# DLRM tower on one core: columns of the grams turned two at a time instead of singly

## The diff under test

`S` is laid out so that two columns of one duo lie side by side, and one transpose turns both (128 columns of weights in place of 64). The turned columns then fill 128 partitions, one column of the two in each half, and `U` has 192 rows in each of two sides in place of 384 on 64 partitions. C steps per duo go from 7 to 4, transposes in them from 26 to 13. A duo has two split steps in place of three: the first turns 128 rows of both sides at once (4 transposes of 128x128, giving two of the three blocks of `Zp`), the second turns the 64 rows left, per sample a transpose for the low side and an ordinary matmul with the identity for the high side. ScalarE's rounding and VectorE's subtraction follow these two steps, the first over 512 columns, the second over 256. The rows of `W_top1` are put in the new order on the host. A wait for weights moves from half 4 to half 3.

```diff
-    COLUMNS = [range(c, min(c + 4, F)) for c in range(1, F, 4)]
-    BLOCKS = [range(1, 3), range(3, 5)] + COLUMNS[1:]
+    TWOS = (F - 1) // 2
+    COLUMNS = [range(t, min(t + 4, TWOS)) for t in range(0, TWOS, 4)]
+    BLOCKS = [range(0, 1), range(1, 2)] + [range(t, min(t + 2, TWOS)) for t in range(2, TWOS, 2)]
...
-        rows_so_far += len(block) * block[-1]
-    assert rows_so_far == PAIRS
+        rows_so_far += len(block) * (2 + 2 * block[-1])
+    assert 2 * rows_so_far == PAIRS
...
-        return [("split", d, kp) for kp in range(KP)]
+        return [("split", d, i) for i in range(2)]
...
-        S = sb("S", [P, F - 1, 2, DUO_J], f32)
+        S = sb("S", [P, 2, F - 1, DUO_J], f32)
-        U = sb("U", [P, GROUP, PAIRS], f32)
+        U = sb("U", [P, GROUP, PAIRS // 2], f32)
...
-                for i, c in enumerate(COLUMNS[b]):
-                    turned = nc.tensor.transpose(bank[0:DUO_J, i * P:i * P + MT], S[0:MT, c - 1, d % 2, :],
-                                                 ident[0:MT, 0:MT])
+                for i, t in enumerate(COLUMNS[b]):
+                    two = S[0:MT, d % 2, 2 * t:2 * t + 2, :].rearrange("p f j -> p (f j)")
+                    turned = nc.tensor.transpose(bank[:, i * P:i * P + MT], two, ident[0:MT, 0:MT])
...
                 for v in range(GROUP):
-                    turned = nc.tensor.transpose(bank[:, v * DUO_J:(v + 1) * DUO_J],
-                                                 U[0:DUO_J, v, kp * P:(kp + 1) * P], ident[0:DUO_J, 0:DUO_J])
+                    if i == 0:
+                        turned = nc.tensor.transpose(bank[:, v * P:(v + 1) * P], U[:, v, 0:P], ident[:, :])
+                        continue
+                    low, high, samples = slice(0, DUO_J), slice(DUO_J, P), slice(v * DUO_J, (v + 1) * DUO_J)
+                    nc.tensor.transpose(bank[low, samples], U[low, v, P:PAIRS // 2], ident[low, low])
+                    turned = nc.tensor.matmul(bank[high, samples], U[high, v, P:PAIRS // 2], ident[high, high],
+                                              start=True, stop=True)
...
-                            wait_out(pe, ("split", d, kp))
+                            wait_out(pe, ("split", d, kp // 2))
...
-                if h == 4:
+                if h == 3:
                     pe.wait_ge(weights_in, 16 * 4)
...
-                n, high, base = len(block), block[-1], block_base[block]
+                n, high, base = len(block), 2 + 2 * block[-1], block_base[block]
                 at = block[0] - COLUMNS[b][0]
-                turned = bank[0:DUO_J, at * P:(at + n) * P].rearrange(
-                    "p (c h f s) -> p h s f c", c=n, h=2, s=PAIR)[:, :, :, 0:high]
-                rows = U[0:DUO_J, :, base:base + n * high].rearrange("p (h s) (f c) -> p h s f c", h=2, c=n)
+                turned = bank[:, at * P:(at + n) * P].rearrange(
+                    "p (t h f s) -> p h s t f", t=n, h=2, s=PAIR)[:, :, :, :, 0:high]
+                rows = U[:, :, base:base + n * high].rearrange("p (h s) (t f) -> p h s t f", h=2, t=n)
...
-                nc.scalar.copy(Zp_hi[:, kp, :], pairs_as_rows(d, kp)).then_inc(Zp_hi_ready, 1)
+                nc.scalar.copy(rows_of(Zp_hi, i), pairs_as_rows(d, i)).then_inc(Zp_hi_ready, 1)
...
-                split = nc.vector.tensor_tensor(Zp_lo[:, kp, :], pairs_as_rows(d, kp),
-                                                Zp_hi[:, kp, :].bitcast(f32), ALU.subtract)
+                split = nc.vector.tensor_tensor(rows_of(Zp_lo, i), pairs_as_rows(d, i),
+                                                rows_of(Zp_hi, i).bitcast(f32), ALU.subtract)
```

More of the change, by code:

```diff
@@ L215, in dlrm_program @@
         raw_ET = ET[:, ET_RING - 1].rearrange("p j h f s -> p (j h f s)")
-        raw_S, raw_w2 = S[:, :, :, :].rearrange("p f a j -> p (f a j)"), w2[:, :, :].rearrange("p k n -> p (k n)")
+        raw_S, raw_w2 = S[:, :, :, :].rearrange("p a f j -> p (a f j)"), w2[:, :, :].rearrange("p k n -> p (k n)")
         raw_places = [(raw_ET, 0), (raw_ET, 1), (raw_ET, 2), (ZH, 0), (ZH, 1),
@@ L413, in turn_columns, with turn_pairs @@
                 bank, full = wait_empty(pe, ("C", d, b))
-                for i, c in enumerate(COLUMNS[b]):
-                    turned = nc.tensor.transpose(bank[0:DUO_J, i * P:i * P + MT], S[0:MT, c - 1, d % 2, :],
-                                                 ident[0:MT, 0:MT])
+                for i, t in enumerate(COLUMNS[b]):
+                    two = S[0:MT, d % 2, 2 * t:2 * t + 2, :].rearrange("p f j -> p (f j)")
+                    turned = nc.tensor.transpose(bank[:, i * P:i * P + MT], two, ident[0:MT, 0:MT])
                 turned.then_inc(full, 1)
-            def turn_pairs(d, kp):
-                if kp == 0:
+            def turn_pairs(d, i):
+                if i == 0:
                     last = {}
@@ L426, in turn_pairs @@
                         pe.wait_ge(bank_out[bank], count)
-                bank, full = wait_empty(pe, ("split", d, kp))
+                bank, full = wait_empty(pe, ("split", d, i))
                 for v in range(GROUP):
-                    turned = nc.tensor.transpose(bank[:, v * DUO_J:(v + 1) * DUO_J],
-                                                 U[0:DUO_J, v, kp * P:(kp + 1) * P], ident[0:DUO_J, 0:DUO_J])
+                    if i == 0:
+                        turned = nc.tensor.transpose(bank[:, v * P:(v + 1) * P], U[:, v, 0:P], ident[:, :])
[4 more added lines that the diff above has]
+                                              start=True, stop=True)
                 turned.then_inc(full, 1)
@@ L489, in gram_rows @@
         def gram_rows(d, i):
-            return S[0:MT, :, d % 2, i * G_SIZE:(i + 1) * G_SIZE]
+            return S[0:MT, d % 2, :, i * G_SIZE:(i + 1) * G_SIZE]
         def on_scalar(b):
@@ L499, in empty_columns, with pairs_as_rows, rows_of @@
                     continue
-                n, high, base = len(block), block[-1], block_base[block]
+                n, high, base = len(block), 2 + 2 * block[-1], block_base[block]
                 at = block[0] - COLUMNS[b][0]
-                turned = bank[0:DUO_J, at * P:(at + n) * P].rearrange(
-                    "p (c h f s) -> p h s f c", c=n, h=2, s=PAIR)[:, :, :, 0:high]
-                rows = U[0:DUO_J, :, base:base + n * high].rearrange("p (h s) (f c) -> p h s f c", h=2, c=n)
+                turned = bank[:, at * P:(at + n) * P].rearrange(
+                    "p (t h f s) -> p h s t f", t=n, h=2, s=PAIR)[:, :, :, :, 0:high]
+                rows = U[:, :, base:base + n * high].rearrange("p (h s) (t f) -> p h s t f", h=2, t=n)
                 copied = nc.scalar.copy(rows, turned) if eng is nc.scalar else nc.vector.tensor_copy(rows, turned)
             copied.then_inc(emptied, 1)
-        def pairs_as_rows(d, kp):
-            return psB[PLACE["split", d, kp][0]][:, 0:DUO]
+        def pairs_as_rows(d, i):
+            bank = psB[PLACE["split", d, i][0]]
+            if i == 0:
+                return bank[:, :].rearrange("p (v k j) -> p k v j", v=GROUP, k=2)
+            return bank[:, 0:DUO].rearrange("p (k v j) -> p k v j", k=1, v=GROUP)
+        def rows_of(split, i):
+            return split[:, 0:2 if i == 0 else KP].rearrange("p k (v j) -> p k v j", v=GROUP)[:, 2 * i:]
         def empty_part(eng, d, p):
@@ L575, in empty_gram_first, with round_pairs @@
                 nc.scalar.copy(gram_rows(d, i), gram_samples(g, 0)).then_inc(G_first[g % 2], 1)
-            def round_pairs(d, kp):
-                wait_full(act, ("split", d, kp))
-                if kp == 0 and d:
+            def round_pairs(d, i):
+                wait_full(act, ("split", d, i))
+                if i == 0 and d:
                     wait_full(act, ("part", d - 1, M1 - 1))
-                nc.scalar.copy(Zp_hi[:, kp, :], pairs_as_rows(d, kp)).then_inc(Zp_hi_ready, 1)
+                nc.scalar.copy(rows_of(Zp_hi, i), pairs_as_rows(d, i)).then_inc(Zp_hi_ready, 1)
             def load_Zd(d):
@@ L655, in empty_gram, with split_pairs @@
                 nc.vector.copy_predicated(gram_rows(d, i), mine, gram_samples(g, 1)).then_inc(G_out[g % 2], 1)
-            def split_pairs(d, kp):
-                dve.wait_ge(Zp_hi_ready, KP * d + kp + 1)
-                split = nc.vector.tensor_tensor(Zp_lo[:, kp, :], pairs_as_rows(d, kp),
-                                                Zp_hi[:, kp, :].bitcast(f32), ALU.subtract)
-                split.then_inc(bank_out[PLACE["split", d, kp][0]], 1)
+            def split_pairs(d, i):
+                dve.wait_ge(Zp_hi_ready, 2 * d + i + 1)
+                split = nc.vector.tensor_tensor(rows_of(Zp_lo, i), pairs_as_rows(d, i),
+                                                rows_of(Zp_hi, i).bitcast(f32), ALU.subtract)
+                split.then_inc(bank_out[PLACE["split", d, i][0]], 1)
             for psum in psG:
@@ L727 @@
     W1 = x["W_top1"]
-    blocks = [(1, 3), (3, 5)] + [(c, min(c + 4, F)) for c in range(5, F, 4)]
-    rows = []
+    twos = (F - 1) // 2
```

(13 more changed lines are left out.)

## The program it belongs to

```python
e = jnp.stack([tbl_0[ids[:, 0]], ..., tbl_25[ids[:, 25]]], axis=1)       # (2048, 26, 128)
combined = jnp.concatenate([dense_output[:, None, :], e], axis=1)         # (2048, 27, 128)
interactions = jnp.einsum('bfd,bgd->bfg', combined, combined)             # a 27x27 gram per sample
iu, ju = jnp.triu_indices(27, k=1)
z = jnp.concatenate([dense_output, interactions[:, iu, ju]], axis=1)      # 128 + 351 columns
h = jnp.concatenate([z, dense_output], axis=1)                            # 607 columns
h = jnp.maximum(h @ W_top1 + b_top1, 0.0)                                 # 512
h = jnp.maximum(h @ W_top2 + b_top2, 0.0)                                 # 256
y = h @ W_top3                                                            # (2048, 1)
```

## Where the time went without the edit

| | before |
|---|---|
| median of 3 runs | 390.98 us (383.17 to 391.92) |
| the profiled execution's own time | 388.16 us |
| its span in the trace | 386.4 us |
| PE (TensorE matmul) busy | 362.7 us (94%) |
| PEld (TensorE weight load) busy | 332.0 us (86%) |
| DVE (VectorE) busy | 244.7 us (63%) |
| ACT (ScalarE) busy | 135.2 us (35%) |
| POOL (GpSimd) busy | 265.1 us (69%) |
| matmuls of the turned columns (L415), x208 | 24.6 us busy |
| matmuls of the turns back (L429), x96 | 8.2 us busy |
| chain that ended last, by engine | PE 84%, POOL 9%, DMA 3%, issue 3% |

### Profiler output for the unedited kernel

One profiled execution on the slowest core, in us unless ns is written; L12 is line 12 of the kernel. 1 busy time (PEld: TensorE's weight loads), 2 busy tenths in 40 slices (PEclk: granted clock), 3 DMA queues, 4 the chain that ended last, 5 costly groups with the idle time before them and its releaser, 6 DMA issues.

```text
span 386.4 us, 9964 instructions
## 1 busy us (share of the span) xinstructions
PE 362.7 (94%) x4320; PEld 332.0 (86%) x4320; DVE 244.7 (63%) x303; ACT 135.2 (35%) x347; POOL 265.1 (69%) x280
## 2 busy tenths in 40 slices
PE   0888789889999999999999999999999999999997
PEld 0766779869998999989998999989998999989886
DVE  3898969746675766577574866567574866633131
ACT  2255335323233422353233332333333432335231
POOL 5788777777777777777777777777777777771000
PEclk9999999989999999999999999999999999999999
DMA  7999843433233322433333432333323422220000
GB/s 158 237 235 207 259 129 90 93 95 85 64 83 104 90 76 70 97 94 90 78 78 94 109 83 70 91 94 85 81 63 98 110 83 63 57 70 22 15 2 0
DMA packets 20132, 36.73 MB, mean 95 GB/s; under 512 B 6157, under 2 KB 9877, under 8 KB 20090
## 3 DMA queue, kind: packets, MB, share of 16 engines
q0 software_dynamic: 8704, 17.84, 18.5%
q1 hardware_dynamic: 5338, 9.08, 9.9%
q10 hardware_dynamic: 6048, 9.18, 8.9%
HBM read 36.07 MB, written 0.01 MB: 93 GB/s over the span
## 4 chain that ended last, share of the span: by engine, by line
PE 84%; POOL 9%; DMA 3%; issue 3%; DVE 0%; ACT 0%; POOLq 0%
PE psB L379 33%; PE psG L405 14%; PE psB L448 9%; POOL E L304 9%; PE psB L363 8%; PE psB L455 7%; PE psB L415 5%; PE psB L443 4%; DMA E<-tbl,gidx 3%; PE psB L429 2%; PE psB L460 2%; DMA gidx<-gather_idx 0%; ACT ET L546 0%; DVE U L505 0%; DVE h L523 0%
## 5 line engine op out<-in xcount | busy, mean ns | idle before, releaser
L304 POOL DMA_INDIRECT E<-tbl,gidx x272 | 264.2, 971 | 84.4 <-issue 82.3
L635 DVE TENSOR_TENSOR one_hot<-oidx,psR 125x1024 fp32r<-125x1024 int32 (+1 forms) x152 | 178.5, 1190 | 86.8 <-PE psB L379 82.3
L379 PE MATMUL psB<-one_hot,tab_hi 125*128 125x256 f32 x592 | 109.3, 307 | 13.0 <-ACT tab_hi L530 9.9
L379 PE MATMUL psB<-one_hot,tab_lo 125*128 125x256 f32 x592 | 97.7, 287 | 2.9 <-DVE tab_lo L640 2.6
L379 PEld LDWEIGHTS psB<-one_hot,tab_hi 125*128 125x128 f32 x592 | 82.2, 193 | 18.6 <-issue 11.3
L379 PEld LDWEIGHTS psB<-one_hot,tab_lo 125*128 125x128 f32 x592 | 83.0, 194 | 4.7 <-DVE tab_lo L640 4.7
L405 PE MATMUL psG<-ET 128*52 128x52 f32 x2048 | 62.0, 214 | 1.0 <-issue 1.0
L405 PEld LDWEIGHTS psG<-ET 128*52 128x52 f32 x2048 | 54.4, 128 | 9.4 <-issue 3.6
L546 ACT COPY ET<-psB 128x512 f32<-128x512 f32 (+3 forms) x80 | 44.5, 574 | 49.2 <-PE psB L363 49.2
L575 ACT COPY S<-psG 116x208 f32<-116x208 f32 x64 | 21.3, 333 | 71.3 <-PE psG L405 64.2
L363 PE MATMUL psB<-ident,E 128*128 128x128 f32 x272 | 41.9, 276 | 3.5 <-DMA E<-tbl,gidx 3.5
(11 more groups left out here) (38 smaller groups left out, 148.4 us busy)
## 6 DMA issues: line engine op xcount, KB each, us to landing
oidx<-hot_idx ACTq DMA_DIRECT2D x28, 256.0 KB, 3.6
E<-tbl,gidx POOLq DMA_INDIRECT x272
ET<-tbl SPq DMA_DIRECT2D x3, 448.0 KB
oidx<-hot_idx SPq DMA_DIRECT2D x4, 256.0 KB, 14.1
dense<-dense_pairs SPq DMA_DIRECT2D x8, 128.0 KB, 2.5
ZH<-tbl SPq DMA_DIRECT2D x2, 448.0 KB
S<-tbl SPq DMA_DIRECT2D x2, 448.0 KB
oidx<-hot_idx ACTq DMA_DIRECT2D x7, 128.0 KB, 3.0
```

What stands on the lines that cost most here:

```text
L304: nc.gpsimd.indirect_dma_start(E[:, n % SLOTS, i, :], None, gathered[feature_and_tile(n, i)[0]], bass.IndirectOffsetOnAxis(ap=gidx[:, 4 * ...
L379: product = nc.tensor.matmul(bank[:, t % 2 * DUO:(t % 2 + 1) * DUO], tab[0:ROWS_P, TABLE_BASE[t] + k0 + i, :], one_hot[0:ROWS_P, m % RING, ...
L635: nc.vector.tensor_tensor(one_hot[0:ROWS_P, m % RING, 0:many], ids, rows, ALU.is_equal).then_inc(hot_full[m % RING], 1)
```

## Expected

TensorE was taken to set the time from about 78 us, with GpSimd's gathers close behind. Seven duos at 0.95 us less 0.5 us give 6 us saved, so 384.8 us was predicted, range 378 to 390 us.

## Measured

Slower: a run takes 0.61% more time than it did.

| | before | after |
|---|---|---|
| median of 33 runs each | 388.13 us (383.17 to 391.92) | 388.69 us (386.53 to 395.46) |
| ratio to the kernel before, 95% interval | 1 | 1.0061 (1.0036 to 1.0085) |
| the profiled execution's own time, and its span | 388.16 us, 386.4 us | 386.57 us, 384.7 us |
| PE busy | 362.7 us | 361.4 us |
| DVE busy | 244.7 us | 241.4 us |

By that ratio the change made the kernel a little slower, by 0.6%, some 2.4 us; the ratio goes by the fast runs of each kernel, those within 1.5% of its fastest (20 of 33 before, 31 of 33 after), and over all runs the medians differ by 0.6 us only. Either way the forecast gain is not there.

What follows compares the result with a forecast made beforehand.

Steps and rivals of the forecast that it cites:

- The columns: Transposes of columns on TensorE: 26 taking 2.52 us become 13 taking some 1.3 us, so a duo gains 1.2 us.
- The turns back: Transposes of U on TensorE: 12 took 0.82 us; now 4 of full size (0.42 us) and 8 small ones (0.6 to 0.8 us).
- the eight small ones: Small turns of U on TensorE, four of them ordinary float32 matmuls, put at 0.6 to 0.8 us.
- The four transposes of full size: Full 128x128 turns back of U on TensorE, put at 0.42 us for the four.
- What reaches the end: TensorE's duo falls from 44.2 to about 43.2 us, above GpSimd's 42.2 us, so most of the saving reaches the end.
- the gathers are close behind: GpSimd's gathers, 0.94 us each and 0.30 us between them, 34 a duo, take 42.2 us and wait for nobody.
- The rival that was named: TensorE waits for gathered rows turned before landing: 2 us in each of seven duos, 399 us; slower by over 2%: 0.05.
- Copies to U: Copies of turned columns to U shrink, but were taken as hidden except in the last duo; no size given.
- The last duo: Nothing hides rounding and subtraction there; the first subtraction covers twice the columns and holds the perceptron back some 0.5 us.

## Looking back

### Why the prediction was wrong

It forecast 384.8 us, 1.6% faster than the 390.98 us that it started from; by the ratio of the runs the kernel became 0.6% slower. That its 388.69 us lie inside the stated 378 to 390 us is luck: the 390.98 us were the median of 3 runs, and over 33 runs the kernel before takes 388.13 us. The mechanism that it counted on was there, and one term of its sum was mis-sized by more than the whole gain.

**The columns: right.** It gave 1.2 us a duo for 13 transposes in place of 26. The trace has 2.43 us a duo before (0.32, 1.19 and 0.92 us in three places) and 1.15 us after (0.33 and 0.82 us).

**The turns back: the step that failed.** The prediction put the eight small ones, four transposes and four ordinary float32 matmuls of 64x64, at 0.6 to 0.8 us. They take 1.72 us a duo. In a line they would have cost what it said, an estimate of 0.76 us (a transpose every 0.07 us, a matmul of two passes 0.12 us, four of each); what it put at nothing, without a reason, is the stall at the changes between the two, 1.0 us a duo. The four transposes of full size ahead of them take 0.53 us in place of 0.42 us. So the whole of the turns back went from 0.86 us to 2.25 us a duo, plus 1.4 us, against 1.3 us that the columns save. Another 0.1 us a duo stands with other steps in their new order (turns of gathered rows 3.74 us a duo in place of 3.52 us, products of the second layer 3.17 us in place of 3.27 us). The measured duo is 44.47 us in place of 44.22 us; seven duos of that and the 0.34 us that the last one lost make some 2.1 us, and the measured 0.6% is 2.4 us. The sum itself had a small slip: its terms give 0.8 to 1.0 us a duo, and not up to 1.1 us.

**Main cause.** In the second split step a transpose on one half of the rows and a matmul on the other take turns, four pairs a duo, and TensorE stalls at the changes, some 0.24 us a pair. With the transpose alone exchanged for an ordinary matmul of the same 64x64, still in turn with the other side, the step fell from 1.72 to 0.61 us and the kernel to 0.9815 (0.9741 to 0.9889) of the time before. With the same operations merely ordered by side it took 0.95 us, and the kernel 0.9872. So with that one exchange the gain is what was forecast and a little more: the stall is where it went.

**What stalls.** Not the half of the rows: two matmuls of 64x64 on different halves ran at the same time, starting 0.01 us apart. Not transpose against matmul: in the kernel before, with every second turn made by a matmul of the same rows and the same 128 columns of weights, the matmul followed the transpose after 0.06 us. But two ordinary matmuls on different halves, one with 128 columns of weights and one with 64, took 0.61 us a pair in place of some 0.34 us. A change of the weights' columns costs by itself, too, with the rows all but kept (125 and 128): in the kernel before, four one-hot products with 128 columns of weights take 0.57 us up to a gram with 52 columns, and 0.48 us up to a turn of gathered rows with 128 columns, so 0.09 us goes at the change:

```profile
174.62 0.64 PE L379 MATMUL psB<-one_hot,tab_lo 125*128 125x256 f32 x4
175.19 0.98 PE L405 MATMUL psG<-ET 128*52 128x52 f32 x32
...
176.68 0.64 PE L379 MATMUL psB<-one_hot,tab_lo 125*128 125x256 f32 x4
177.16 0.60 PE L363 MATMUL psB<-ident,E 128*128 128x128 f32 x4
```

Not every difference counts: with both sides turned by matmuls over all rows, a gram with 52 columns started 0.05 us after a matmul with 64, no later than one pair of passes after the other. That the same thing stalls the changed kernel is in part argued: its transpose and its matmul stand in the rows with the same 64x64, and the two in turn on one and the same half were not tried at that size. The Trainium skill, page "TensorEngine Tiling (Array Packing)", section "Key Properties", says that a change of the tiling mode, not just of the tile, drains TensorE; the 0.24 to 0.27 us a pair and the 0.09 us at one change agree with that. The Trainium skill, page "TensorEngine Tiling (Array Packing)", section "Restrictions", says that float32 transposes can't be had with column tiling, by which a transpose of 64 columns would not be a 64x64 tile; that its shape was another is our reading, no row states it.

**What reaches the end: right, and tighter than said.** TensorE did set the time: the variants that shortened its duo by 0.8 and 1.1 us against the changed kernel gained 1.9% and 2.4% on it. That the gathers are close behind (42.2 us a duo in the prediction) is so too: with both sides turned by matmuls over all rows, a duo of 43.2 us and a kernel at 0.9776, the chain that ended last ran through them for 69% of the span, and TensorE waited 0.49 us for the last rows. The rival that was named, turns of gathered rows ahead of their landing, did not come: TensorE waited 2.6 us for such rows in all, and 3.5 us before.

**Copies to U: hidden, but barely.** The prediction counted them as hidden. In the changed kernel they are: TensorE waited 1.1 us for them in all. With them doubled (the columns turned two at a time, U and the splits as before) it waited 13.6 us, and the kernel took 1.0292 of the time before, for VectorE's copies queue behind its one-hot matrices of 1.2 us (and stretches of that run had a lower granted clock).

**The last duo: the term was of the right kind.** 0.5 us were put down for the doubled first subtraction; it took 0.69 us in place of a third of 1.09 us, but the stalled second split stood on the path there and covered it.

### What to carry to other kernels

Price small TensorE operations by what stands next to them: a line of equal transposes every 0.07 us says nothing of the same transpose between matmuls of another tile. Keep operations of one shape together, or make both sides the same operation: then two halves of the rows run at once and the step costs a third. And when one engine's work shrinks by a few per cent, ask which engine is next; here the gathers needed 42.2 us where TensorE needed 44.2 us.

### What the runs showed of the hardware that was not expected

Two 64x64 float32 matmuls on different halves of the rows overlap almost wholly, though they write the same PSUM bank: sixteen passes of 0.22 us each in 0.61 us. The Trainium skill, page "TensorE: Matmul & The Clock Gate", section "Part 3: Packing small matmuls", states a distance of about 4 ns between the starts of such tiles; the trace has some 0.01 us or less, which agrees.

The granted clock fell in stretches, several of them right behind a pause of TensorE. In the kernel before, two idle spells, 1.72 us ahead of 78.03 us and 0.80 us ahead of 79.69 us, stand before this stretch (window us: length, PE busy and count, clock, DMA share, GB/s):

```profile
80.00:90.00 10.00, 9.71 (x138) 0.83 0.30 80
```

With transposes and matmuls in turn in the kernel before, the pauses at the same place were 2.55 us and 0.62 us, and the clock was low from the end of the first on (the four turns of gathered rows behind it took 1.12 us in place of 0.66 us):

```profile
60.00:80.00 20.00, 16.83 (x200) 0.89 0.30 87
80.00:90.00 10.00, 10.00 (x97) 0.53 0.30 79
```

A mean of 0.53 says that most of that stretch ran at the lower level, 1.2 GHz, and the four one-hot products that take 0.72 us elsewhere take 1.22 us there. By the share that was not granted, an estimate, the two stretches lose 2.2 and 4.7 us, and the one of the kernel before loses 1.7 us; so some 5 us of that variant's excess is lower clock, beside its longer split step (0.97 us a duo). The profiled execution of the changed kernel paused for 0.94, 0.95 and 0.89 us between 69 and 82 us and kept a clock of 1.00; it came to the same products of the second layer at 156.11 us and the kernel before at 158.58 us, which is why its span is the shorter one though its duo is the longer. A fall without a pause stands in the variant with matmuls of two shapes in turn, where TensorE was busy throughout:

```profile
200.00:240.00 40.00, 40.00 (x462) 0.96 0.32 88
```

What decides whether a pause costs clock was not tried.
